# A fused gated cross-attention and expert kernel: context loads moved ahead of the last stage, statistics and a transpose moved to the end of its steps

### What is the reference?

```python
# x: 32 x 100 x 256, ctx: 32 x 361 x 256; D = 256, E = 8 experts, hidden 1024
x = x + tanh(g_xattn[0]) * L0_xattn(layernorm(x), ctx, ctx)   # softmax attention, low-rank weights
x = x + tanh(g_ffn[0])  * L0_ffn(layernorm(x))                # top-2 routing, the higher expert index wins
x = x + tanh(g_xattn[1]) * L1_xattn(layernorm(x), ctx, ctx)   # no softmax
x = x + tanh(g_ffn[1])  * L1_ffn(layernorm(x))                # quantised

def L1_xattn(q, k, v):
    scale = 1 / sqrt(S)
    return (q * scale) @ ((k * scale).T @ v)      # per batch

def L1_ffn(x):
    h = layernorm(x) * gamma + beta
    h = qlinear(h, w1, b1)      # rows quantised to -128..127 by their abs max, weights to -1, 0, 1
    h = gelu(h)
    return qlinear(h, w2, b2)
```

### What does the change do?

- SyncE: each of the first eight context loads of stage 3 waits only until the hidden products of the last slot of the expert whose weights lie there are done (`used` now holds this slot number for every expert). The waits on gathers go; the bias load waits for the output products of the expert below it.
- GpSimd: gathers 0 to 3 are issued ahead of the first two normalisations, gather 4 behind them, and in a step the gather stands between scale and shift of another tile. `inv1` and the addition of the output bias come in a step of lag 6 instead of 7.
- DVE: `bn_stats` of gathered rows moves from the start of a step to its end, its `bn_aggr` into the next step; the reciprocal of the quantisation scale moves from the start of the next step to the end of the same one.
- PE: the turn of the normalised rows moves from the start of step `t + 1` to the end of step `t`.
- Head: in step 0 of stage 1 DVE takes two tiles of statistics instead of eight ahead of the first maximum, PE makes `q_tile(1)` earlier and one small product a step later.

The diff, cut to its core:

```diff
-FLIP_STEP = [None, 1, 8]
-BACK_STEP = [None, 5, 14]
+FLIP_STEP = [None, 2, 8]
+BACK_STEP = [0, 5, 14]
...
-        used = sb("used", [1, 4], I32)
+        used = sb("used", [1, 2 + E], I32)
...
+        B1_LAST = (at[0] - 1) // EW
...
# SyncE
-            n_used = sp.value_load(used[0:1, 2:3], min_val=NTOK // P, max_val=SLOTS)
-            ge_alone(sp, h1_done, n_used)
-            load_ctx3(0)
-            load_ctx3(1)
-            for s in yg_in:
-                sp.wait_ge(s, 16)
-            ge_alone(sp, y_done, n_used)
-            for b in range(2, RING3):
-                t = last_tile(b) - 1
-                sp.wait_ge(yg_in[t % 2], 16 * (t // 2 + 1))
+            behind_ctx = [((b + 1) * CTX - 1) // EW for b in range(RING3)]
+            for b in range(RING3):
+                if b == 0 or behind_ctx[b] > behind_ctx[b - 1]:
+                    at_end = sp.value_load(used[0:1, 2 + behind_ctx[b]:3 + behind_ctx[b]], min_val=CA, max_val=SLOTS)
+                    ge_alone(sp, h1_done, at_end)
                 load_ctx3(b)
-                if b == 5:
-                    sp.dma_start(b1_bc, b1l.partition_broadcast(P)).then_inc(b1l_in, 16)
+            at_end = sp.value_load(used[0:1, 2 + B1_LAST:3 + B1_LAST], min_val=CA, max_val=SLOTS)
+            ge_alone(sp, y_done, at_end)
+            sp.dma_start(b1_bc, b1l.partition_broadcast(P)).then_inc(b1l_in, 16)
...
# GpSimd, stage 3
-            gather(0)
-            gather(1)
-            norm_scale(0)
-            norm_shift(0)
-            gather(2)
-            norm_scale(1)
-            norm_shift(1)
-            gather(3)
+            for t in range(4):
+                gather(t)
+            for t in range(2):
+                norm_scale(t)
+                norm_shift(t)
+            gather(4)
             for step in range(STEPS3):
-                if (t := tile_at(step, 7)) is not None:
-                    pool.wait_ge(q1_done, t + 1)
-                    gp.tensor_scalar(inv1[:, t:t + 1], ...)
-                if (t := tile_at(step, 0)) is not None and t >= 4:
-                    gather(t)
...
+                if (t := tile_at(step, 2)) is not None and t >= 2:
+                    norm_scale(t)
+                if (t := tile_at(step, 0)) is not None and t >= 5:
+                    gather(t)
+                if (t := tile_at(step, 2)) is not None and t >= 2:
+                    norm_shift(t)
-                if (t := tile_at(step, 7)) is not None:
+                if (t := tile_at(step, 6)) is not None:
...
                     gp.tensor_tensor(X[:, t, 0:D], X[:, t, 0:D], gb2_bc, ALU.add).then_inc(xb_ready, 1)
-                if (t := tile_at(step, 2)) is not None and t >= 2:
-                    norm_scale(t)
-                if (t := tile_at(step, 2)) is not None and t >= 2:
-                    norm_shift(t)
+                if (t := tile_at(step, 6)) is not None:
+                    pool.wait_ge(q1_done, t + 1)
+                    gp.tensor_scalar(inv1[:, t:t + 1], ...)
...
# PE, stage 1
                 if i == 0:
                     scales_by_band()
+                    q_tile(1)
...
+                if i == 1:
                     pe.wait_ge(og_ready, 1)
...
-                if (t := STARTS_AT.get(i + 1)) is not None:
+                if i > 0 and (t := STARTS_AT.get(i + 1)) is not None:
                     q_tile(t)
...
# PE, stage 3
             for step in range(STEPS3):
-                if (t := tile_at(step, 1)) is not None:
-                    pe.wait_ge(xn3_ready, t + 1)
-                    ge(pe, xqT_ready, min(t - 3, NT))
-                    transposes(0, xn3, P, KC).then_inc(t31_done, 1)
...
                 batches(step, 3)
+                if (t := tile_at(step, 0)) is not None:
+                    pe.wait_ge(xn3_ready, t + 1)
+                    ge(pe, xqT_ready, min(t - 3, NT))
+                    transposes(0, xn3, P, KC).then_inc(t31_done, 1)
                 if step < 3:
                     keep_busy(8)
...
# ScalarE
-                for b in due(step, quarter, 1.52):
+                for b in due(step, quarter, 1.57):
                     oT_copy(b)
...
# DVE, stage 1
-            scales_back(0)
-            stats1(1, range(4, 8))
+            stats1(1, range(4, 6))
...
-                if i == 0:
-                    stats1(1, range(8, 12))
+                if i < 2:
+                    stats1(1, range(6 + 3 * i, 9 + 3 * i))
...
# DVE, stage 3
             for step in range(STEPS3):
-                if (t := tile_at(step, 6)) is not None:
-                    dve.wait_ge(q1_done, t + 1)
-                    v.reciprocal(amx[:, t, 2:3], amx[:, t, 1:2]).then_inc(q2_done, 1)
-                if (t := tile_at(step, 0)) is not None:
-                    dve.wait_ge(yg_in[t % 2], 16 * (t // 2 + 1))
-                    v.bn_stats(st[:, t % 2, :], X[:, t, 0:D]).then_inc(stat3_seq, 1)
...
-                if (t := tile_at(step, 0)) is not None:
+                if (t := tile_at(step, 1)) is not None:      # now behind bn_aggr(mv4)
                     dve.wait_ge(stat3_seq, t + 1)
                     v.bn_aggr(mv3[:, t, :], st[:, t % 2, :]).then_inc(mv3_ready, 1)
...
+                if (t := tile_at(step, 5)) is not None:      # now the end of the step
+                    dve.wait_ge(q1_done, t + 1)
+                    v.reciprocal(amx[:, t, 2:3], amx[:, t, 1:2]).then_inc(q2_done, 1)
+                if (t := tile_at(step, 0)) is not None:
+                    dve.wait_ge(yg_in[t % 2], 16 * (t // 2 + 1))
+                    v.bn_stats(st[:, t % 2, :], X[:, t, 0:D]).then_inc(stat3_seq, 1)
```

More of the change, by code:

```diff
@@ L593, in norm_shift @@
                 gp.tensor_scalar(nb3[:, t:t + 1], rs3[:, t:t + 1], mv3[:, t, 0:1], -1.0, ALU.mult, ALU.mult).then_inc(nb3_ready, 1)
-            gather(0)
-            gather(1)
-            norm_scale(0)
-            norm_shift(0)
-            gather(2)
-            norm_scale(1)
-            norm_shift(1)
-            gather(3)
-            for step in range(STEPS3):
-                if (t := tile_at(step, 7)) is not None:
-                    pool.wait_ge(q1_done, t + 1)
-                    gp.tensor_scalar(inv1[:, t:t + 1], amx[:, t, 1:2], wdq[:, 0:1], 1.0, ALU.mult, ALU.mult).then_inc(inv1_ready, 1)
-                if (t := tile_at(step, 0)) is not None and t >= 4:
-                    gather(t)
+            for t in range(4):
[4 more added lines that the diff above has]
+            gather(4)
+            for step in range(STEPS3):
                 if (t := tile_at(step, 8)) is not None:
@@ L621, in _ @@
                     gp.tensor_tensor(X[:, t, 0:D], X[:, t, 0:D], gb2_bc, ALU.add).then_inc(xb_ready, 1)
-                if (t := tile_at(step, 2)) is not None and t >= 2:
-                    norm_scale(t)
-                if (t := tile_at(step, 2)) is not None and t >= 2:
-                    norm_shift(t)
+                if (t := tile_at(step, 6)) is not None:
+                    pool.wait_ge(q1_done, t + 1)
+                    gp.tensor_scalar(inv1[:, t:t + 1], amx[:, t, 1:2], wdq[:, 0:1], 1.0, ALU.mult, ALU.mult).then_inc(inv1_ready, 1)
         @block.tensor
@@ L763, in _ @@
                     scores(i)
+                if i == B - 2:
+                    invert_plan(1, 400, TA, CA)
                 if i == 0:
                     scales_by_band()
-                if i == B - 2:
-                    invert_plan(1, 400, TA, CA)
-                if i in BACK_STEP:
+                    q_tile(1)
+                elif i in BACK_STEP:
                     rows_to_batches(BACK_STEP.index(i))
                 if i == 0:
+                    pe.wait_ge(vo_in, 16)
+                    pe.wait_ge(effv_done, 1)
+                    for c in range(KC):
+                        for f in range(KC):
+                            mm(PS[:, 4 + c, 0:D], eff_v[:, f, c * P:(c + 1) * P], raw_o[:, f, :], start=(f == 0), stop=(f == KC - 1))
                     pe.wait_ge(gT_ready, 1)
-                    pe.wait_ge(vo_in, 16)
                     for c in range(KC):
@@ L1006, in _ @@
             qT_copy(0)
-            act.wait_ge(og_done, 1)
-            copy(flat(og[:, :, :]), PS[:, 3, 64:64 + KC * E]).then_inc(og_ready, 1)
+            qT_copy(1)
             for i in range(STEPS1):
@@ L1014, in _ @@
                     exps(i)
-                if (t := STARTS_AT.get(i + 1)) is not None:
+                if i > 0 and (t := STARTS_AT.get(i + 1)) is not None:
                     qT_copy(t)
                 if i == 0:
+                    act.wait_ge(og_done, 1)
+                    copy(flat(og[:, :, :]), PS[:, 3, 64:64 + KC * E]).then_inc(og_ready, 1)
                     act.wait_ge(prod_done, 2)
@@ L1415, in plan_b @@
                 elif piece == 36:
-                    ins = v.tensor_scalar(used[0:1, 2:3], bcum[0:1, E - 1:E], float(CA), None, ALU.add)
+                    ins = v.tensor_scalar(used[0:1, 2:2 + E], bcum[0:1, :], float(CA), None, ALU.add)
                 if piece <= 36:
@@ L1617, in _ @@
```

(16 more changed lines are left out.)

### What does the profiler show before the change?

The page is one execution under the profiler, slowest core; times in us unless marked ns, Lnnn a source line. Parts: engine busy times, 40 slices in busy tenths (PEclk is TensorE's granted clock), DMA queues, the critical chain, the costliest instruction groups (busy, mean ns, idle before and its releaser), DMA issues.

```text
span 591.2 us, 13252 instructions
## 1 busy us (share of the span) xinstructions
PE 554.7 (94%) x4163; PEld 492.7 (83%) x4187; DVE 351.1 (59%) x1082; ACT 305.5 (52%) x801; POOL 194.1 (33%) x381
## 2 busy tenths in 40 slices
PE   9999999999999999999999999948589999999977
PEld 7888888887888889999999999938568888888856
DVE  2475555567767753333333333351479899999894
ACT  2234554554422333333333333363289899999975
POOL 3111300111351111111111111127558677776331
PEclk9899999999999999999999999978789999999999
DMA  8977699887328927111111111158956776772001
GB/s 309 377 304 277 241 291 349 276 262 200 107 79 321 347 70 307 47 37 36 36 36 36 36 36 40 39 150 251 328 166 183 201 200 194 201 187 51 28 19 37
DMA packets 33011, 98.89 MB, mean 167 GB/s; under 512 B 3850, under 2 KB 20145, under 8 KB 30017
## 3 DMA queue, kind: packets, MB, share of 16 engines
q1 hardware_dynamic: 22896, 86.41, 42.7%
q0 software_dynamic: 5264, 7.53, 6.6%
q10 hardware_dynamic: 4800, 4.31, 2.1%
HBM read 85.21 MB, written 13.02 MB: 166 GB/s over the span
## 4 chain that ended last, share of the span: by engine, by line
PE 75%; DVE 8%; DMA 5%; issue 4%; ACT 3%; POOL 2%; DVEq 1%; ACTq 0%; PEldq 0%
PE PS L826 16%; PE PS L818 16%; PE PS L725 7%; PE PS L705 6%; DMA X<-slot_outputs,pos_u 5%; PE PS L893 4%; PE PS L883 4%; PE PS L696 4%; PE PS L736 4%; PE PS L945 3%; PE PS L913 2%; PE PS L873 2%; PE PS L714 1%; PE PS L738 1%; PE PS L675 1%
## 5 line engine op out<-in xcount | busy, mean ns | idle before, releaser
L1052 ACT ACTIVATE WK<-PS,WK 128x128 f32<-128x128 f32 x256 | 72.6, 371 | 145.5 <-PE PS L818 111.5
L818 PEld LDWEIGHTS PS<-WK 128*128 128x128 f32 x928 | 107.3, 192 | 3.0 <-issue 2.1
L818 PE MATMUL PS<-WK 128*128 128x128 f32 x928 | 108.9, 276 | 0.2 <-DVE WK L1479 0.2
L826 PE MATMUL PS<-W2A,WK 128*128 x464 | 105.5, 380 | 2.3 <-issue 1.4
L826 PEld LDWEIGHTS PS<-W2A,WK 128*128 128x128 f32 x464 | 85.9, 190 | 14.2 <-issue 3.7
L955 ACT ACTIVATE WK<-PS 128x200 f32<-128x200 f32 (+2 forms) x162 | 50.8, 340 | 78.0 <-PE PS L725 37.3
L1479 DVE COPY WK<-W1A 128x512 f32 x128 | 49.2, 428 | 37.4 <-PE PS L818 33.6
L1534 DVE SCALAR_TENSOR_TENSOR WK<-PS,tg,b_bc 128x256 f32<-128x256 f32 x32 | 15.5, 483 | 75.8 <-PE PS L826 71.2
L893 PE MATMUL PS<-W2A,W1A 128*128 128x100 f32 (+1 forms) x384 | 49.7, 281 | 0.7 <-ACT W2A L955 0.7
L893 PEld LDWEIGHTS PS<-W2A,W1A 128*128 128x128 f32 (+1 forms) x384 | 47.5, 197 | 3.0 <-ACT W2A L955 1.3
L883 PE MATMUL PS<-W2A,W1A 128*128 128x100 f32 (+1 forms) x384 | 46.1, 270 | 1.5 <-ACT W2A L955 1.5
(11 more groups left out here) (263 smaller groups left out, 1023.7 us busy)
## 6 DMA issues: line engine op xcount, KB each, us to landing
W1A<-in_ctx_pack SPq DMA_DIRECT2D x44, 745.0 KB, 4.9
W2A<-in_ctx_pack SPq DMA_DIRECT2D x20, 745.0 KB, 5.7
W1A<-in_w1m SPq DMA_DIRECT2D x8, 1024.0 KB, 9.6
W2A<-in_w2m SPq DMA_DIRECT2D x8, 1024.0 KB, 10.5
slot_outputs<-WK ACTq DMA_DIRECT2D x32, 128.0 KB, 1.7
out<-W2A SPq DMA_DIRECT2D x25, 128.0 KB, 4.3
token_rows<-X SPq DMA_DIRECT2D x2, 1290.0 KB, 9.3
token_rows<-X SPq DMA_DIRECT2D x3, 645.0 KB, 8.8
```

Source lines behind the costliest of these rows:

```text
L818: last = mm(PS[:, half, c * P:(c + 1) * P], w1s[k][:, cols], xsT[:, k, :], start=(k == 0), stop=(k == KC - 1))
L826: last = mm(PS[:, 4, 0:D], hT[:, c, :], W2[:, e, c, :], start=(c == 0), stop=(c == HC - 1))
L1052: last = nc.scalar.activation(hT[:, n, :], PS[:, half, c * P:(c + 1) * P], ACT.Relu, bias=b1s[:, r, n:n + 1])
```

### What were the times without the change?

| | |
|---|---|
| median of 3 runs | 592.58 us (590.76 to 593.24) |
| the profiled execution | 592.94 us, span 591.2 us, mean granted clock 0.976 |
| PE busy | 554.7 us, 94% |
| DVE busy | 351.1 us, 59% |
| ACT busy | 305.5 us, 52% |
| POOL busy | 194.1 us, 33% |
| chain that ended last | PE 75%, DVE 8%, DMA 5%, issue 4%, ACT 3%, POOL 2% |

### Faster or slower?

The kernel now needs 1.2% less time.

| | before | after |
|---|---|---|
| median | 591.67 us (590.62 to 593.24, 4 runs) | 586.14 us (584.24 to 586.17, 4 runs) |
| ratio, 95% interval | 1 | 0.988 (0.9844 to 0.9916) |
| the profiled execution, its span | 592.94 us, 591.2 us | 584.24 us, 582.5 us |

The kernel is about 1% faster, by 5.5 us as the medians have it and by 7.1 us (5.0 to 9.2) as the ratio and the ends of its interval have it, for example 591.67 x (1 - 0.988) = 7.1.

The account below looks back on a forecast made before the run. A chain through gathers was taken to set the last stage's start, PE to bound it later; 4.0 + 1.6 + 1.5 + 0.5 = 7.6 us gained gave 585.0 us, range 578.5 to 590.5 us.

Parts of the forecast that it names:

- The path from seam to end: Last stage behind its start: PE bounds it, 75.88 of 80 us busy at full clock, so the start's gain reaches the end.
- The chain at the seam: Seam into last stage: tile 0 no longer waits for gather 5, 5.2 us, less 1.2 us for four earlier gathers: 4.0 us.
- The clock: Ten microseconds after PE's idle time at the seam, mean clock 0.66: about half of 3.4 us loss regained, estimated 1.6 us.
- The steady state: Last stage, 460 to 540 us: gathers hold DVE less, gaining 1.5 us of the 4.1 us that PE idles.
- The head: Head of the kernel: a gain of 0.5 us at most.
- The feared new chain: Last stage: later aggregate, shift behind a gather's issue; 0.4 us late in 25 steps loses 10 us, 595 us; slower: 0.07.

### Why was the prediction right, and where its terms were off?

**The main cause.** Tile 0's residual stood in DVE's program order behind the statistics of tile 5, and those waited for a gather that was slowed by context loads on the same DMA engines: 7.3 us from its issue to its statistics, and at most 3.85 us in the run that moved only the loads. In the kernel before, the gather was issued at 410.45 us, the statistics started at 417.77 us, and the residual at 418.12 us, although PE had turned its input by 412.94 us. Its issue was late too: GpSimd waited 1.62 us for an earlier gather ahead of it, and that one had taken 6.1 us. Each of two edits, made alone, removed the wait, and each was worth the whole gain: with the context loads alone moved into the expert stage the kernel took 0.9881 of the time before (0.9829 to 0.9933), with DVE's order alone changed 0.9882 (0.9833 to 0.9931), with both and all the rest 0.988 (0.9844 to 0.9916). The prediction gave the whole seam one price and did not ask which half of the change paid for it; the two halves do not add up, since they cure one wait. With either one the residual starts 14.7 to 14.9 us behind the last expert output, close behind PE's turn of its input at 14.3 us, and nothing is left there for the other.

**The path from seam to end.** The prediction held that PE bounds the rest, so that what the seam gains reaches the end. From tile 0's first hidden product to the end of the span it was 163.9 us before and 162.8 us after: the gain arrived in full, plus 1.1 us.

**The chain at the seam, forecast at 4.0 us (5.2 us of waiting removed, less 1.2 us for four gathers put ahead of the first normalisation).** From the last expert output to tile 0's residual the time fell from 19.8 to 16.2 us, 3.6 us. The first term was right: the residual started 5.18 us behind the end of PE's turn before and 0.04 us behind it after. The second was too small: PE's turn started 14.25 us behind the last expert output before and 15.80 us after, 1.55 us later, and 5.1 less 1.55 is the 3.6 us. With the context loads where they were, the same order on GpSimd, PE and ScalarE cost 2.1 us (14.26 us without it and 16.34 us with it, both with DVE's new order). So this part of the change took from the seam: 5.5 us were gained up to tile 0's hidden product by the whole change, 6.8 us by the loads alone and 6.4 us by DVE's order alone. The loads and DVE's order together, with GpSimd's old order, were not run.

**The clock, forecast at 1.6 us.** From residual to hidden product it was 9.15 us before and 7.28 us after, 1.9 us less. The traces show where: from the residual to ScalarE's quantisation it was 3.75 us before (418.12 to 421.87) and 3.77 after (412.44 to 416.21), and from there to the hidden product 5.40 and 3.51 us. In that second stretch PE does the same work, and its twelve context products took 2.72 us before and 1.58 after. The mean granted clock of the ten microseconds that hold this stretch was 0.66 before (420 to 430 us), a mixture of the levels 1.2 and 2.4 GHz, and 1.00 after (410 to 420 us), 2.4 GHz throughout. PE had idled 5.44 us ahead of the first quantised turn before and 0.33 us after. The Trainium skill, "TensorE: Matmul & The Clock Gate", section "Part 1: The HAM clock gate", has the clock follow how busy PE has recently been; these two traces agree. One idle time alone does not decide it: 1.83 us ahead of the second quantised turn stand in the trace after, with a mean clock of 1.00 from 420 to 430 us, and in that of the context loads alone, with 0.83.

**The steady state, forecast at 1.5 us, because gathers hold DVE less.** From the hidden product to the end it gave 1.1 us between before and after, in one pair of traces. Seven traces bear the term out: 163.9, 164.1, 164.5 and 164.6 us with DVE's old order for all or all but one tile, 162.4, 162.8 and 163.1 us with its new order, 1.5 us less in the mean. DVE waited 3.0 to 3.8 us for gathers from 440 to 560 us in the four, and at most 0.2 us in the three. PE's busy time from 460 to 540 us, from whose 4.1 us of idle time the prediction took the term, does not show it: 75.88 us before and 77.15 after, but 77.29 us in the kernel with only its head changed.

**The head, forecast at 0.5 us at most.** Alone it gave nothing that can be measured, a ratio of 1.0015 (0.9989 to 1.0041). PE does get ahead: at 40.53 us it wants the rows of scales that come back from DRAM, which it used at 44.17 us before. But then it stands 2.38 us for them, where before it waited for nothing.

**The feared new chain** (the aggregate a step later, then a normalisation scale, a gather's issue and a shift ahead of ScalarE) did not set the pace. It did use up its slack once: in the seam GpSimd's shift ended at 417.89 us, and ScalarE, idle for it 0.26 us, began its normalisation at 417.92 us. What the prediction did not see is that the same order on GpSimd is ruinous without DVE's part: GpSimd's, PE's and ScalarE's parts alone took 652.56 us, 1.0999 of before (1.0929 to 1.107), because the gather, the statistics and an aggregate behind them then close a round; one such round took 9.07 us.

**Total.** 7.6 us were forecast. The terms measured in the last stage are 3.6 + 1.9 + 1.1 = 6.6 us and 0 from the head; the timed gain is 7.1 us by the ratio and 5.5 us by the medians. Against this pair of traces the forecast had 0.4 us too much for the seam's chain, 0.3 too little for the clock, 0.4 too much for the steady state and 0.5 too much for the head. The measured 586.14 us lie 1.1 us from the forecast 585.0 us; that it is no more is in part luck, since single executions of the kernel before ranged from 589.75 to 596.13 us.

**One instruction left behind the wait.** Moving only the statistics of tile 5 to the end of DVE's step gave 4.1 us (0.9931, 0.9894 to 0.9968). The residual was as early as with DVE's whole new order (14.7 us), the hidden product was not (26.2 us behind the last expert output, 22.6 with the whole order): the reciprocal of tile 0's scale stood behind them at their new place, from 418.07 to 420.32 us. So the gain belongs to having all of tile 0's chain ahead of the wait, not to one pair of instructions. The Trainium skill, "PSUM — Partial Sum Buffer", section "Engine vs sequencer instructions", calls the queues of ScalarE, VectorE and GpSimdE strict FIFO; the trace agrees: an instruction of 0.15 us whose input was there stood 2.25 us.

### What carries over to other kernels?

On an engine that runs in program order, a wait for a DMA belongs behind everything in the step that other engines are waiting for, and all of it: the one ready instruction that is left behind the wait takes over the delay (here 2.25 us). When a change has two cures for one wait, a late gather made early and a blocked instruction put ahead, expect the gain once, not twice. Two traces of one kernel's stage can differ by 2 us (192.9 and 195.0 us for the last stage as it was before), so read a gain of 1 us from several. Before an order is changed on one engine, follow the round that it closes with the others; here three engines' part without the fourth's cost 59 us.

### What was not expected of the hardware?

- Eight context loads of 745 KB beside the expert stage cost it nothing that the trace shows: DMA rose from 0.12 to 0.30 of its time between 250 and 300 us, and PE was busy 50.00 of 50 us in both. From the expert output at 251.31 us to the last one it took 147.0 us before, and 147.1 us after (from 249.16 us).
- The gather of 128 rows took 7.3 us from issue to its statistics beside the first eight context loads. With no context load issued since 377.3 us it took 3.93 us (402.03 to 405.96 us in the kernel after, DVE waiting for it), and 6.15 us in the kernel with only the loads moved, where later loads of the ring were issued from 1 us behind it.
- GpSimd waited 3.16 us for the small store of scales (4.5 KB) in the kernel before and 5.87 us in the kernel with the new head alone, although it was issued at nearly the same time (30.72 and 30.85 us); the runs do not show what it met on its way.
